# Seven pairs of row tiles of the last aggregation computed by one level of Strassen's scheme

## What was changed

The first two row tiles of the last aggregation stay as they were. The other 14 are taken as seven pairs. For a pair the 256 x 2048 block of the adjacency matrix is seen as 2 x 2 quadrants, each of one row tile by half of the columns (1024, in two runs of 512), and z as 2 x 2 quadrants, each of half of the rows by 256 features. Instead of eight products of quadrants the kernel makes seven (the Winograd form of Strassen's scheme). Each runs over eight blocks of 128 rows with 3 matmuls of 256 moving columns, so a pair takes 7 x 8 x 3 = 168 matmuls of 256 columns in place of 2 x 16 x 3 = 96 of 512.

VectorE makes the sums of quadrants: four of z (T1 to T4, once for each half of the rows) before and beside the first pair, and four of the adjacency block (P1 to P4) for each pair, each 128 x 1024. Each of the seven left operands of a pair is split as before (copy by ScalarE, subtraction by VectorE, 128 x 1024 each), into four buffers of this size. VectorE adds the seven products to the residual in pieces of 256 columns, with one partial sum in SBUF that ScalarE starts by a copy of the first product. The loads are cut in quadrants of 512 KB. The seven pairs are written out one after the other, without a loop of the engine's. The buffers of SBUF are arranged anew: those used only in the first stages share their place with new ones, and the large tensors lie at multiples of 1 KB.

The core of the diff:

```diff
+    E = D // 2
+    PAIRS = NT // 2 - 1
...
+        FORMS = ("M1", "N6", "N7", "M2", "N5", "N4", "N3")
...
+        RAW = dict(M1="A11", N6="P2", N7="P3", M2="A12", N5="P1", N4="A22", N3="P4")
+        OPERAND = dict(M1="B11", N6="T2", N7="T3", M2="B21", N5="T1", N4="T4", N3="B22")
+
+        def pair_bank(q, name):
+            return (G + 7 * q + FORMS.index(name)) % 8
...
@@ the loads (SyncE)
+            def load_quad(q, name):
+                v, h = 2 * q + 2 + (name[1] == "2"), int(name[2]) - 1
+                src = adj_t_blocks[v, :, :].rearrange("p (g h n) -> h p g n", g=2, h=2)[h, :, :, :]
+                sp.dma_start(homes[q][name].rearrange("p (g n) -> p g n", g=2), src).then_inc(s_quad[name], 16)
...
+            for q in range(2, PAIRS):
+                wait_low(q - 2, "N3")
+                load_quad(q, "A21")
+                wait_low(q - 1, "N6")
+                sp.wait_ge(s_praw, 4 * q)
+                load_quad(q, "A22")
+                store(2 * q - 1, s_taken, 7 * (q - 2) + 6)
+                wait_low(q - 1, "N7")
+                load_quad(q, "A11")
+                store(2 * q - 2, s_taken, 7 * (q - 2) + 7)
+                wait_low(q - 1, "M2")
+                load_quad(q, "A12")
@@ the products (TensorE)
-            with pe.Fori(1, NT // 2) as i:
-                pe.wait_ge(s_o, 2 * i - 1)
-                aggregate(SPLIT3 + 2 * i + 1, FIRST, 0)
-                pe.wait_ge(s_o, 2 * i)
-                aggregate(SPLIT3 + 2 * i + 2, FIRST + 1, 1)
+
+            def pair_product(q, name):
+
+                f = 7 * q + FORMS.index(name)
+                if f in (6, 7):
+                    pe.wait_ge(s_o, f - 5)
+                if f >= 8:
+                    pe.wait_ge(s_taken, f - 7)
+                pe.wait_ge(s_bhi, SPLIT_Q + f + 1)
+                pe.wait_ge(s_blo, SPLIT_Q + f + 1)
+                dst = acc[:, pair_bank(q, name), 0:E]
+                for j in range(H):
+                    if q == 0 and j in (0, G) and name in T_READY:
+                        pe.wait_ge(s_tlo, T_READY[name][j // G])
+                    m = slice(j * P, (j + 1) * P)
+                    ins = product(dst, (unit(blk_hi, f % S)[:, m], unit(blk_lo, f % S)[:, m]),
+                                  operand(OPERAND[name], j), j == 0, j == H - 1)
+                ins.then_inc(s_form, 1)
+
+            T_READY = dict(N6=(1, 4), N7=(2, 5), N5=(6, 7), N4=(3, 8))
+            pe.wait_ge(s_z, NT)
+            for q in range(PAIRS):
+                for name in FORMS:
+                    pair_product(q, name)
@@ the high parts (ScalarE)
+            def split_form(q, name):
+                i = FORMS.index(name)
+                f = 7 * q + i
...
+                if f < S:
+                    act.wait_ge(s_acc, TILE3 + 1 + f // 2)
+                else:
+                    act.wait_ge(s_form, f - S + 1)
+                nc.scalar.copy(unit(blk_hi, f % S), homes[q][raw]).then_inc(s_bhi, 1)
+
+            def copy_m1(q):
+                act.wait_ge(s_form, 7 * q + 1)
+                if q > 0:
+                    act.wait_ge(s_taken, 7 * q - 3)
+                nc.scalar.copy(part[:, :], acc[:, pair_bank(q, "M1"), 0:E]).then_inc(s_m1, 1)
@@ VectorE: sums, low parts and results of a pair
+                nc.vector.tensor_tensor(h[name], a, b, ALU.add).then_inc(s_praw, 1)
...
+            def take_u2(q, n):
+                done(q, "N6")
+                chained(nc.vector.tensor_tensor(upper(q, 0), upper(q, 0), product_of(q, "M1"), ALU.add), n + 1)
+                dve.wait_ge(s_m1, q + 1)
+                nc.vector.tensor_tensor(part[:, :], part[:, :], product_of(q, "N6"), ALU.add).then_inc(s_taken, 2)
+                dve.wait_ge(s_taken, 7 * q + 2)
+                chained(nc.vector.tensor_tensor(upper(q, 1), upper(q, 1), part[:, :], ALU.add), n + 2)
+
+            def take_u3(q, n):
+                done(q, "N7")
+                nc.vector.tensor_tensor(part[:, :], part[:, :], product_of(q, "N7"), ALU.add).then_inc(s_taken, 1)
+                dve.wait_ge(s_taken, 7 * q + 3)
+                low = res[:, 2 * q + 3, :].rearrange("p (h n) -> p h n", h=2)
+                u3 = part[:, :].rearrange("p (h n) -> p h n", h=1).broadcast_to([P, 2, E])
+                chained(nc.vector.tensor_tensor(low, low, u3, ALU.subtract), n + 3)
...
+            for q in range(1, PAIRS):
+                n += 3
+                more = q + 1 < PAIRS
+                split_form(q, "N5")
+                take_u2(q, n)
+                if more:
+                    raw_p(q + 1, "P1")
+                split_form(q, "N4")
+                take_u3(q, n)
+                split_form(q, "N3")
+                if more:
+                    raw_p(q + 1, "P2")
+                take_c11(q)
+                if more:
+                    split_form(q + 1, "M1")
+                    raw_p(q + 1, "P3")
+                take_n5(q)
+                if more:
+                    raw_p(q + 1, "P4")
+                    split_form(q + 1, "N6")
+                take_c21(q)
+                if more:
+                    split_form(q + 1, "N7")
+                take_c12(q)
+                if more:
+                    split_form(q + 1, "M2")
```

More of the change, by code:

```diff
@@ L65, in two_layer_graph_conv @@
         act_lo = sb("act_lo", [P, NT, D], fp32r)
-        nxt = sb("nxt", [P, NT, D])
         res = sb("res", [P, NT, D])
@@ L74, in two_layer_graph_conv @@
         blk_hi = sb("blk_hi", [P, 2, N], fp32r)
-        blk_lo = sb("blk_lo", [P, 2, N], fp32r)
[L76 to L82, removed]
+        tr = sb("tr", [P, 2, N])
+        with ExitStack() as first_use:
+            nxt = first_use.enter_context(nc.sbuf_tensor("nxt", [P, NT, D], fp32))
+            nat = first_use.enter_context(nc.sbuf_tensor("nat", [P, 2, N], fp32))
+            hT_hi = first_use.enter_context(nc.sbuf_tensor("hT_hi", [P, 2, D], fp32r))
+            hT_lo = first_use.enter_context(nc.sbuf_tensor("hT_lo", [P, 2, D], fp32r))
+            blk_raw = first_use.enter_context(nc.sbuf_tensor("blk_raw", [P, 2, N], fp32))
+        nxt_r = sb("nxt_r", [P, NT, D], fp32r)
+        nat_r = sb("nat_r", [P, 2, N], fp32r)
+        late = [sb("late0", [P, N // 2]), sb("late1", [P, N // 2])]
+        blk_lo = sb("blk_lo", [P, 2, N], fp32r)
+        spare = sb("spare", [P, N // 2])
+        part = sb("part", [P, E])
+        same_row = spare[:, 0:G * P].rearrange("p (c m) -> p c m", c=G)
+        ident = spare[:, G * P:(G + 1) * P]
+        ident2 = spare[:, (G + 1) * P:(G + 2) * P]
         row_part = sb("row_part", [P, NT, G])
@@ L109, in unit @@
             return t[:, s // 2, (s % 2) * (N // 2):(s % 2 + 1) * (N // 2)]
+        FORMS = ("M1", "N6", "N7", "M2", "N5", "N4", "N3")
+        SPLIT_Q = SPLIT3 + 2
+        tr_slot = [unit(tr, c) for c in range(S)]
+        homes = [dict(A11=tr_slot[2], A12=tr_slot[3], A21=tr_slot[0], A22=tr_slot[1], P1=spare[:, :],
+                      P2=unit(blk_raw, 1)),
+                 dict(A11=late[0][:, :], A12=late[1][:, :], A21=tr_slot[0], A22=tr_slot[3], P1=spare[:, :],
+                      P2=tr_slot[1], free=tr_slot[2])]
@@ new lines, in two_layer_graph_conv @@
+        for q in range(2, PAIRS):
+            h = homes[q - 1]
+            homes.append(dict(A11=h["A21"], A12=h["A12"], A21=h["free"], A22=h["P2"], P1=h["P1"], P2=h["A22"],
+                              free=h["A11"]))
+        for h in homes:
+            h["P3"], h["P4"] = h["A21"], h["A11"]
+        RAW = dict(M1="A11", N6="P2", N7="P3", M2="A12", N5="P1", N4="A22", N3="P4")
+        OPERAND = dict(M1="B11", N6="T2", N7="T3", M2="B21", N5="T1", N4="T4", N3="B22")
+        def pair_bank(q, name):
+            return (G + 7 * q + FORMS.index(name)) % 8
@@ new lines, in z_tiles, with form @@
+        def z_tiles(g):
+            return slice(2 * G * g, 2 * G * g + G), slice(2 * G * g + G, 2 * G * (g + 1))
+        def form(name, g):
+            u, l = z_tiles(g)
+            if name == "T1":
+                return act_hi[:, u, E:], act_lo[:, u, E:]
+            if name == "T2":
+                return tuple(nat_r[:, g, h * G * E:(h + 1) * G * E].rearrange("p (i n) -> p i n", n=E)
+                             for h in range(2))
+            k = u if name == "T3" else l
+            return nxt_r[:, k, E:], nxt_r[:, k, 0:E]
@@ new lines, in raw_form, with operand @@
+        def raw_form(name, g):
+            u, l = z_tiles(g)
+            if name == "T1":
+                return late[g][:, :].rearrange("p (i n) -> p i n", n=E)
+            if name == "T2":
+                return nat[:, g, G * E:].rearrange("p (i n) -> p i n", n=E)
+            return nxt[:, u if name == "T3" else l, 0:E]
+        def operand(name, j):
+            g, i = j // G, j % G
+            u, l = 2 * G * g + i, 2 * G * g + G + i
+            if name == "B11":
+                return act_hi[:, u, 0:E], act_lo[:, u, 0:E]
+            if name == "B21":
+                return act_hi[:, l, 0:E], act_lo[:, l, 0:E]
```

(218 more changed lines are left out.)

## The computation

```python
h = relu(layernorm(x))
x = x + (adj @ (h @ weight) + bias)
h = relu(layernorm(x))
s = (adj + adj.T) * 0.5 + eye(N)
deg = s.sum(axis=1)
dinv = where(deg > 0, deg ** -0.5, 0)
L = dinv[:, None] * s * dinv[None, :]
out = x + (adj @ L) @ h            # computed as adj @ (L @ h)
```

## Baseline

| | before |
|---|---|
| time, median of 3 runs | 588.17 us (587.96 to 588.28) |
| profiled execution, time | 587.7 us |
| its span in the trace | 585.9 us |
| granted TensorE clock, mean | 1.00 |
| TensorE matmul busy | 579.8 us (99% of the span), 2588 matmuls |
| TensorE weight load busy | 479.7 us (82%) |
| VectorE busy | 294.3 us (50%) |
| ScalarE busy | 251.3 us (43%) |
| DMA | 97.77 MB, 167 GB/s on average |

### Profiler output for the unedited kernel

One profiled execution on the slowest core, in us unless ns is written; L12 is line 12 of the kernel. 1 busy time (PEld: TensorE's weight loads), 2 busy tenths in 40 slices (PEclk: granted clock), 3 DMA queues, 4 the chain that ended last, 5 costly groups with the idle time before them and its releaser, 6 DMA issues.

```text
span 585.9 us, 8511 instructions
## 1 busy us (share of the span) xinstructions
PE 579.8 (99%) x2588; PEld 479.7 (82%) x2588; DVE 294.3 (50%) x372; ACT 251.3 (43%) x811; POOL 53.9 (9%) x58
## 2 busy tenths in 40 slices
PE   8999999999999999999999999999999999999997
PEld 6888888888888888888888888888888888888886
DVE  6888656664654647866653543643522322323220
ACT  4678796775775762532325122145512112112110
POOL 0433411131131130000000000000000000000000
PEclk9999999999999999999999999999999999999999
DMA  7997989766666386999866766432242343343201
GB/s 230 246 192 155 251 250 275 196 206 187 181 215 185 101 216 169 227 235 234 210 197 191 197 198 187 141 111 72 94 159 94 107 157 98 109 151 101 96 18 36
DMA packets 74067, 97.77 MB, mean 167 GB/s; under 512 B 5952, under 2 KB 55104, under 8 KB 69952
## 3 DMA queue, kind: packets, MB, share of 16 engines
q1 hardware_dynamic: 71456, 92.95, 56.3%
q0 software_dynamic: 2304, 4.20, 4.3%
q10 hardware_dynamic: 288, 0.39, 0.2%
HBM read 76.55 MB, written 20.97 MB: 166 GB/s over the span
## 4 chain that ended last, share of the span: by engine, by line
PE 99%; DVE 0%; POOL 0%; issue 0%; ACT 0%; POOLq 0%
PE acc L305 32%; PE acc L307 32%; PE acc L306 32%; PE acc L314 1%; PE acc L338 1%; PE acc L398 1%; PE acc L431 0%; DVE hT_lo L720 0%; DVE res L960 0%; ACT hT_hi L503 0%; POOL ident L267 0%; POOL ident L263 0%; POOL ident L264 0%; POOLq L267 0%; POOLq L981 0%
## 5 line engine op out<-in xcount | busy, mean ns | idle before, releaser
L305 PE MATMUL acc<-act_hi,blk_hi 128*128 128x512 f32 (+1 forms) x768 | 298.9, 389 | 0.0
L307 PE MATMUL acc<-act_hi,blk_lo 128*128 128x512 f32 (+1 forms) x768 | 298.8, 389 | 0.0
L306 PE MATMUL acc<-act_lo,blk_hi 128*128 128x512 f32 (+1 forms) x768 | 298.8, 389 | 0.0
L307 PEld LDWEIGHTS acc<-act_hi,blk_lo 128*128 128x128 f32 x768 | 144.2, 188 | 30.1
L306 PEld LDWEIGHTS acc<-act_lo,blk_hi 128*128 128x128 f32 x768 | 144.2, 188 | 29.8
L305 PEld LDWEIGHTS acc<-act_hi,blk_hi 128*128 128x128 f32 x768 | 144.2, 188 | 29.8
L743 DVE TENSOR_TENSOR blk_lo<-tr,blk_hi 128x1024 fp32r<-128x1024 f32 (+2 forms) x64 | 111.1, 1735 | 97.8 <-ACT blk_hi L605 57.4
L522 ACT ACTIVATE blk_hi<-tr 128x128 fp32r<-128x128 f32 x256 | 75.3, 296 | 39.1 <-issue 18.7
L663 ACT CAST blk_hi<-tr 128x2048 fp32r<-128x2048 f32 x16 | 30.6, 1913 | 125.7 <-PE acc L307 125.7
L605 ACT CAST blk_hi<-tr 128x1024 fp32r<-128x1024 f32 x32 | 33.7, 1052 | 111.7 <-PE acc L307 98.3
L960 DVE TENSOR_TENSOR res<-acc,res 128x512 f32 (+1 forms) x16 | 11.1, 692 | 106.0 <-PE acc L307 106.0
(11 more groups left out here) (65 smaller groups left out, 248.2 us busy)
## 6 DMA issues: line engine op xcount, KB each, us to landing
nat<-in_adj_dram SPq DMA_DIRECT2D x64, 256.0 KB, 5.6
adj_t_blocks<-tr SPq DMA_DIRECT2D x16, 1024.0 KB, 3.9
nat<-in_adj_dram SPq DMA_DIRECT2D x128, 128.0 KB, 3.2
tr<-adj_t_blocks SPq DMA_DIRECT2D x32, 512.0 KB, 5.0
tr<-adj_t_blocks SPq DMA_DIRECT2D x16, 1024.0 KB, 4.8
res<-in_L_gnn_bias_dram POOLq DMA_DIRECT2D x16, 256.0 KB, 10.1
out_dram<-res SPq DMA_DIRECT2D x62, 64.0 KB, 1.6
res<-in_x_dram SPq DMA_DIRECT2D x8, 256.0 KB, 7.2
```

Source lines behind the costliest of these rows:

```text
L305: nc.tensor.matmul(dst, w[0], a[0], start=first, stop=False)
L306: nc.tensor.matmul(dst, w[0], a[1], start=False, stop=False)
L307: return nc.tensor.matmul(dst, w[1], a[0], start=False, stop=last)
```

## Timing with the edit

New time over old: 0.9833, so faster.

| | before | after |
|---|---|---|
| time, median | 588.22 us (587.96 to 588.31) | 578.22 us (578.03 to 578.65) |
| ratio after to before | | 0.9833 (95% interval 0.9821 to 0.9846) |
| span of the profiled execution | 585.9 us | 576.2 us |
| matmuls | 2588 | 3092 |
| VectorE busy | 294.3 us (50%) | 390.1 us (68%) |

The time fell by 10.0 us, and between the two profiled executions, whose traces are read here, by 9.7 us (587.7 to 578.0). TensorE's timeline of the changed kernel answers to the earlier trace rows. Its columns are start, duration, engine, line, operation and operands, and idle time before it; lines 407 to 409 are the three matmuls of a product.

A forecast was written before the change was run, and what follows sets the result against it. TensorE was taken to bound the last aggregation. From 588.2 us, 11.2 us saved in seven pairs and 3.5 us added for TensorE idling behind VectorE gave 580.5 us, range 571 to 590.

The forecast's parts named there:

- the wait for VectorE: Around the second pair, sixteen extra operations on z make VectorE late and TensorE idle: 3 to 4 us, 3.5 in the sum.
- A fixed price for each matmul, beside its columns: Pairs of the last aggregation: 0.013 us per matmul at any width, so 256 columns take 0.120 us; seven pairs save 11.2 us.
- the other reading that the prediction weighed: Pairs: the time beyond the columns goes with the columns, so 256 take 0.1133 us and seven pairs save 19 us.
- Weight loads hide behind 256 columns: Pairs: weight loads should still hide, as matmuls of 16 columns follow each other at 0.100 us, below either pace.
- The strongest way to a slower kernel: Pairs: weight loads hide only in part, pace about 0.135 us, a pair 22.7 us, time 598 us; slower overall: 0.17.
- Behind the second pair VectorE fits: Each pair: VectorE's work is 18 us without waits, 13.4 for sums and low parts, 4.5 for results, against TensorE's 19 to 20.

## Afterwards

### Why the prediction was right

The cause of the 10.0 us: one product of quadrants less in eight, with matmuls that became narrower by half and not cheaper by half. A pair of tiles took 96 matmuls of 512 columns at 0.2267 us, 21.76 us, and takes 168 of 256 columns at 0.120 us, 20.16 us. Seven pairs save 11.2 us; 1.9 us is given back where TensorE waits for VectorE, and about 0.4 us is gained at the two ends. That makes the 9.7 us between the two profiled executions. The forecast, 580.5 us, was 2.3 us too high, most of it in one term, the wait for VectorE.

**A fixed price for each matmul, beside its columns.** The prediction took 0.013 us beside the columns from the distance of matmuls of 512 columns, held it to be the same for 256, and so set 0.120 us for these. The trace after shows 24 matmuls in 2.88 us, which is 0.120. With the old scheme and all matmuls of these tiles cut to 256 columns the kernel took 597.28 us in place of 587.97, a tile 11.52 us in place of 10.88. So the narrower matmuls alone cost about 9 us, and the other reading that the prediction weighed, a price that goes with the columns, by which they would have cost nothing, falls. Leaving out one product in eight saves 7 x 24 x 0.120 = 20.2 us. The net is the 11.2 us. That one price holds for both widths was in part luck, as it depends on the placement: with the high and low parts of the weights moved by 320 and 512 bytes, 512 columns took 0.233 us, 0.020 beyond their columns, and 256 took 0.118 us, 0.011 beyond.

The Trainium skill (TensorE: Matmul & The Clock Gate, Back-to-back issue gap) lists 262 cycles for 256 columns and 518 for 512 for a single matmul, from which 2.4 us a pair would be an estimate of the saving. The trace differs: at 2.4 GHz 0.120 and 0.2267 us are 288 and 544 cycles, and the saving is 1.6 us.

**Weight loads hide behind 256 columns.** The prediction said so, and it held, with little to spare: 256 columns pay the same 0.013 us as 512. With 128 columns in each matmul of the pairs, at the full clock, the distance was 0.112 us, only 0.008 us under that of 256 columns. The prediction had read a floor of 0.100 us from matmuls of 16 columns; it was too low. That the load of the weights is what sets the 0.112 us is argued, not shown by a run. The Trainium skill (TensorE: Matmul & The Clock Gate, LDWEIGHTS (loading the stationary operand)) states a load time of columns / 1.2 in ns, from which 107 ns is an estimate for the 128 columns of these weights. The 112 ns measured lie close to it.

**The strongest way to a slower kernel**, a pace of 0.135 us because loads hide in part, did not come: inside the products of the pairs the distance is 0.120 us, but for the first matmul behind each of two waits for VectorE, with 0.19 us.

**VectorE makes TensorE idle around the second pair.** The place was right, the size was not: this is the mis-sized term. The prediction said 3 to 4 us and put 3.5 into its sum; the pairs took 143.01 us for 141.12 us of products, so 1.9 us. With the sums of the adjacency quadrants cut short from the second pair on, TensorE had no gap and the kernel took 576.75 us. The prediction priced each of VectorE's operations by its duration, 1.22 us for 1024 columns and some 0.43 us for 256. This is VectorE's timeline in the trace after, start and duration first:

```profile
433.01 1.23 DVE L1141 TENSOR_TENSOR nxt_r<-nxt,nxt_r 128x1024 fp32r<-128x1024 f32 x1 [0.51 <-ACT nxt_r L792]
...
446.51 1.22 DVE L1186 TENSOR_TENSOR spare<-tr 128x1024 f32<-128x1024 f32 x1
447.82 1.23 DVE L1186 TENSOR_TENSOR tr<-spare,late 128x1024 f32<-128x1024 f32 x1
...
453.33 2.36 DVE L906 TENSOR_TENSOR blk_lo<-tr,blk_hi 128x1024 fp32r<-128x1024 f32 x2
455.61 0.41 DVE L1238 TENSOR_TENSOR res<-res,acc 128x256 f32<-128x256 f32 x1
455.94 1.22 DVE L906 TENSOR_TENSOR blk_lo<-late,blk_hi 128x1024 fp32r<-128x1024 f32 x1
```

Two operations begin at 453.33 us and the next one stands 455.61 - 453.33 = 2.28 us behind, 1.14 us each, and one of 256 columns takes 0.33 us. But an operation that reads what the one before it wrote stands farther off, 1.31 us in the two lines of 446.51 and 447.82. From 433.01 us to the low part at 453.33 us, for which TensorE waited last, VectorE had no idle time. It worked through 14 operations of 1024 columns, 8 of 256 and one of 512: 21.2 us at the prediction's prices, 20.3 us by the starts. So the closer spacing makes up some 0.9 us of the 1.6 us by which the term was too large. Where the rest lies stays open.

**Behind the second pair VectorE fits.** The prediction put VectorE's work at 18 us for each pair, below TensorE's 20.16, and that was right: from 460 to 560 us TensorE had no gap, with VectorE busy for 84% of the time, 17.0 us a pair:

```profile
460.00:560.00 100.00, 100.00 (x835) 100.00 (x835) 84.38 (x105) 38.12 (x40) 0.00 (x0) 1.00 0.39 123
```

(Behind the window and its length, the columns are busy time and number for TensorE, its weight loads, VectorE, ScalarE and GpSimd, then the granted clock, the DMA share and GB/s.) VectorE takes ten results for each pair, nine of 256 columns and one of 512, and the prediction wrote nine; the 4.5 us that it set for them is the price of ten.

**The placement at multiples of 1 KB** had no term in the sum, and adds nothing against the kernel before, whose large tensors follow each other in sizes of whole KB already: both ran 619 and 620 matmuls in the same 140 us of an untouched stage. But it isn't idle. With the high and low parts of the weights moved by 320 and 512 bytes against the node features, the changed kernel took 585.08 us and the kernel before 602.18 us. So the scheme is worth 10.0 us at the old distances and 17.1 us at the moved ones, where matmuls of 512 columns slow down and those of 256 don't. An arrangement of the changed kernel with these offsets gives back 6.9 of the 10 us.

### What to carry to other kernels

Where one product in eight is saved by making matmuls narrower, price both sides by distances from start to start: here 12.5% fewer columns became 7.4% less time for TensorE, and a further halving of the width brought the distance only to 0.112 us. Price the added work of the helping engine by distances as well, those of operations that need the one before apart from the others, and look for the place where the old stage's end and the new sums fall together, which here is the only place where that work cost time. When buffers of a kernel bound by TensorE are arranged anew, keep the distances between weights and moving operands as they were, and compare the pace in a stage that the change doesn't touch.

### What the runs showed of the hardware that was not expected

- The pace of matmuls of 512 columns depends on where the weights lie: 601 matmuls in 140 us with the high and low parts of the weights 320 and 512 bytes off a multiple of 1 KB, 619 on it, at the same granted clock; moving all tensors together by 512 bytes changed nothing (619). Matmuls of 256 columns did not slow (0.118 us against 0.120). The loss is not the same behind each matmul. In the kernel before with the weights moved, from 250 to 390 us, the distance is 0.235 and 0.236 us on average behind the two matmuls that move the high parts of the features, which are followed by one with weights from the high parts (320 bytes off). It is 0.229 us behind the one that moves their low parts, which is followed by weights from the low parts (512 bytes off). At the old place all three have 0.227 us. Whether the weights that come next count or the features that move isn't separated, and the mechanism is open. The Trainium skill (SBUF — State Buffer, SBUF: two separate sides) says of TensorE's accesses that they "never wait on anyone", meaning other engines and DMA. No run here tests that; what the runs show is a pace that hangs on placement.
- With 128 columns, 0.112 us apart, the granted clock fell from 2.4 to 1.2 GHz at the end of a wait with 1.57 us of idle time and stayed there for the 218 us left, though TensorE had no gap behind it; in the changed kernel with 256 columns the two waits (0.50 and 0.94 us of idle time) left the clock at 1.00. The width of the matmuls and the length of the wait differ together here, so which of them brought the clock down, and what held it down, isn't settled.
